# A transformer block on one core: the prologue cut per head and per tile, weight casts moved from ScalarE to GpSimd, and layernorm transposes moved to another PSUM bank

### What does this kernel compute?

```python
mod = silu(c) @ W_mod + b_mod
sh_msa, sc_msa, g_msa, sh_mlp, sc_mlp, g_mlp = split(mod, 6)
x = x + g_msa * attention(layernorm(x) * (1 + sc_msa) + sh_msa, W_qkv, W_out, b_out)
x = x + g_mlp * (gelu((layernorm(x) * (1 + sc_mlp) + sh_mlp) @ W1 + b1) @ W2 + b2)
# attention: qkv = x @ W_qkv; softmax(q k^T / 8) v per head; @ W_out + b_out
```

### What does the change do?

- Loads: x of batch 0 is issued ahead of the condition vector; W_qkv comes in three groups, head pair 0, head pair 1 and the rest (before: pairs 0 and 1 together, then the rest); x of batch 1 is issued after head pair 0.
- Prologue: normalised tiles are transposed one by one; column half 0 is modulated and cast on ScalarE and gets its low part on GpSimd; column half 1 is done wholly on VectorE; the first projections of K and Q are made in the order in which their parts come; five transposes of the identity, whose result nobody reads, are put between the transposes and the projections. The statistics of batch 1 go to the prologue.
- Weights: ScalarE makes only the high parts of W_qkv for pairs 0 and 1; all later high parts, of W_qkv and of `wrest`, are cast by GpSimd, at other pairs than before.
- Layernorm of batches 1 to 3: normalised one pair earlier for batches 1 and 2; transposes write `ps_proj` after the third score tile and after K was copied out (before: `ps_vals`, ahead of the third score tile); ScalarE modulates after its first high half, and GpSimd instead of ScalarE casts the high part; the next Q projection waits for the modulation.

```diff
@@ -181,9 +181,8 @@
...
         x_loaded = [sem(f"x_loaded{b}") for b in range(B)]
-        wqkv_loaded = [sem("wqkv_first_loaded"), sem("wqkv_loaded")]
+        wqkv_loaded = [sem("wqkv_first_loaded"), sem("wqkv_second_loaded"), sem("wqkv_loaded")]
         wrest_loaded = [sem(f"wrest{i}_loaded") for i in range(3)]
-        wrest_hi_ready = sem("wrest_hi_ready")
         bmod_loaded = sem("bmod_loaded")
...
@@ -198,6 +197,12 @@
...
         gates_loaded = [sem("gates_first_loaded"), sem("gates_loaded")]
+        first_xn_ready = sem("first_xn_ready")
+        first_xn_turned = sem("first_xn_turned")
+        first_mod1_ready = [sem(f"first_mod1_ready{c}") for c in range(DC)]
+        first_hi_ready = [sem(f"first_hi_ready{c}") for c in range(DC)]
+        first_lo_ready = [sem(f"first_lo_ready{c}") for c in range(DC)]
+        wqkv_first_lo_ready = sem("wqkv_first_lo_ready")
         xn_ready = sem("xn_ready")
...
@@ -250,14 +255,20 @@
         FIRST = 18
+        WARM = 5
         BODY = 6
-        WQKV_PARTS = {0: (2, 3), 1: (4,), 2: (5,), 3: (6,), 4: (7,)}
+        WQKV_PARTS = {0: 3, 1: 4, 2: 5, 3: 6, 4: 7}
         LN_PARTS = {4: (1, 0), 5: (1, 1), 12: (2, 0), 13: (2, 1), 14: (3, 0), 15: (3, 1)}
-        NORMALISE = {2: 1, 11: 2, 12: 3}
-        MOMENTS = {0: (4, 5, 6, 7), 5: (8, 9), 6: (10, 11), 7: (12, 13), 8: (14, 15)}
-        WREST_FIRST = 5
+        NORMALISE = {1: 1, 10: 2, 12: 3}
+        MOMENTS = {3: (8, 9), 4: (10, 11), 5: (12, 13), 6: (14, 15)}
+        WREST = {6: 0, 7: 1, 8: 2, 9: 3, 13: 4, 14: 5, 15: 6, 16: 7, 17: 8, 18: 9, 19: 10, 20: 11}
+        def ln_part(j):
+            b, c = LN_PARTS[j]
+            return DC * (b - 1) + c
...
@@ -294,13 +305,17 @@
...
             gate_store = nc.dram_tensor("gate_store", (B, 2 * D), F32).ap()
+            sp.dma_start(x_of[0], x_tiles[:, 0, :, :]).then_inc(x_loaded[0], 16)
             sp.dma_start(cond_sb, cond).then_inc(cond_loaded, 16)
-            sp.dma_start(x_of[0], x_tiles[:, 0, :, :]).then_inc(x_loaded[0], 16)
             sp.dma_start(wmod_raw[:, :, 0:2 * D], wmod_dram[:, :, 0:2 * D]).then_inc(wmod_loaded[0], 16)
...
                 sp.dma_start(bmod_col[:, :], b_mod.rearrange("(k p) -> p k", p=P)).then_inc(bmod_loaded, 16)
-            for c in range(DC):
-                sp.dma_start(wqkv_dst[:, c, :, 0:2 * P], wqkv_dram[:, c, :, 0:2 * P]).then_inc(wqkv_loaded[0], 16)
+            for h in range(2):
+                for c in range(DC):
+                    sp.dma_start(wqkv_dst[:, c, :, h * P:(h + 1) * P],
+                                 wqkv_dram[:, c, :, h * P:(h + 1) * P]).then_inc(wqkv_loaded[h], 16)
+                if h == 0:
+                    sp.dma_start(x_of[1], x_tiles[:, 1, :, :]).then_inc(x_loaded[1], 16)
             sp.dma_start(wmod_raw[:, :, 2 * D:6 * D], wmod_dram[:, :, 2 * D:6 * D]).then_inc(wmod_loaded[1], 16)
...
@@ -308,10 +323,8 @@
...
                     sp.dma_start(bias_raw[part:part + 1, g, :], b_row.rearrange("(a n) -> a n", a=1)).then_inc(small_loaded, 16)
-            sp.dma_start(x_of[1], x_tiles[:, 1, :, :]).then_inc(x_loaded[1], 16)
             for c in range(DC):
-                sp.dma_start(wqkv_dst[:, c, :, 2 * P:], wqkv_dram[:, c, :, 2 * P:]).then_inc(wqkv_loaded[1], 16)
+                sp.dma_start(wqkv_dst[:, c, :, 2 * P:], wqkv_dram[:, c, :, 2 * P:]).then_inc(wqkv_loaded[2], 16)
             for i, (raw, w, n) in enumerate(((wout_raw, W_out, PAIRS), (w1_raw, W1, DC), (w2_raw, W2, FC))):
...
@@ -384,19 +397,36 @@
...
-            def wrest_part(i, quarter):
+            def both_parts(raw, hi, lo, n, done):
+                nc.gpsimd.tensor_tensor(raw, raw, w_scale[:, :].to_broadcast([P, n]) if len(raw.shape) == 2 else
+                                        w_scale[:, :].unsqueeze(2).to_broadcast([P, *raw.shape[1:]]), ALU.mult).then_inc(weight_step, 1)
+                step[0] += 1
+                pool.wait_ge(weight_step, step[0])
+                nc.gpsimd.tensor_copy(hi, raw).then_inc(weight_step, 1)
+                step[0] += 1
+                pool.wait_ge(weight_step, step[0])
+                nc.gpsimd.tensor_tensor(lo, raw, hi, ALU.subtract).then_inc(done, 1)
+            def wrest_part(n):
+                i, quarter = n // 4, n % 4
                 raw, hi, lo = ((wout_raw, wout_hi, wout_lo), (w1_raw, w1_hi, w1_lo), (w2_raw, w2_hi, w2_lo))[i]
-                n = PAIRS * D // 4
-                part = slice(n * quarter, n * (quarter + 1))
-                hi, lo = (w[:, :, :].rearrange("p c n -> p (c n)")[:, part] for w in (hi, lo))
-                pool.wait_ge(wrest_hi_ready, 4 * i + quarter + 1)
-                low_part(raw[:, part], hi, lo, n, wrest_ready)
+                w = PAIRS * D // 4
+                part = slice(w * quarter, w * (quarter + 1))
+                hi, lo = (a[:, :, :].rearrange("p c n -> p (c n)")[:, part] for a in (hi, lo))
+                pool.wait_ge(wrest_loaded[i], 16)
+                both_parts(raw[:, part], hi, lo, w, wrest_ready)
...
-                pool.wait_ge(wqkv_hi_ready, h)
-                low_part(wqkv_raw[:, :, h, :], wqkv[:, 0, :, h, :], wqkv[:, 1, :, h, :], None, wqkv_lo_ready)
+                raw, hi, lo = wqkv_raw[:, :, h, :], wqkv[:, 0, :, h, :], wqkv[:, 1, :, h, :]
+                if h == 1:
+                    pool.wait_ge(wqkv_hi_ready, 2)
+                    low_part(raw, hi, lo, None, wqkv_lo_ready)
+                else:
+                    pool.wait_ge(wqkv_loaded[2], 16 * DC)
+                    both_parts(raw, hi, lo, None, wqkv_lo_ready)
...
@@ -445,12 +475,21 @@
...
-            def modulated_lo(b, c):
-                n = b * DC + c
+            def split_modulated(j):
+                b, c = LN_PARTS[j]
+                n = ln_part(j)
+                pool.wait_ge(mod1_ready, n + 1)
+                nc.gpsimd.tensor_copy(xnT_hi[:, c, b, :], mod1[:, 0, :]).then_inc(xnT_hi_ready, 1)
                 pool.wait_ge(xnT_hi_ready, n + 1)
...
                                         ALU.subtract).then_inc(xnT_lo_ready, 1)
+            pool.wait_ge(first_hi_ready[0], 1)
+            nc.gpsimd.tensor_tensor(xnT_lo[:, 0, 0, :], mod1[:, 0, :], xnT_hi[:, 0, 0, :],
+                                    ALU.subtract).then_inc(first_lo_ready[0], 1)
+            wqkv_part(1)
+            wqkv_part(2)
...
@@ -462,15 +501,14 @@
...
                     split_outputs(j - 3, early)
-                if early:
-                    for h in WQKV_PARTS.get(j, ()):
-                        wqkv_part(h)
-                    if j in LN_PARTS:
-                        modulated_lo(*LN_PARTS[j])
-                    if 0 <= j - WREST_FIRST < 12:
-                        wrest_part((j - WREST_FIRST) // 4, (j - WREST_FIRST) % 4)
-                    if j in NORMALISE:
-                        normalise(NORMALISE[j])
+                if j in LN_PARTS:
+                    split_modulated(j)
+                if j in WQKV_PARTS:
+                    wqkv_part(WQKV_PARTS[j])
+                if j in WREST:
+                    wrest_part(WREST[j])
+                if j in NORMALISE:
+                    normalise(NORMALISE[j])
...
@@ -483,28 +521,31 @@
...
-            def wqkv_part(h0, h1):
-                nc.scalar.activation(wqkv[:, 0, :, h0:h1, :], wqkv_raw[:, :, h0:h1, :], ACT.Copy,
-                                     scale=WS).then_inc(wqkv_hi_ready, 1)
-            def modulate(b, c, made):
-                n = b * DC + c
-                slot = c if b == 0 else 0
+            def wqkv_hi_part(h):
+                act.wait_ge(wqkv_loaded[h], 16 * DC)
+                nc.scalar.activation(wqkv[:, 0, :, h, :], wqkv_raw[:, :, h, :], ACT.Copy, scale=WS).then_inc(wqkv_hi_ready, 1)
+            def modulated(b, c, made):
+                return nc.scalar.activation(mod1[:, 0, :], made, ACT.Identity, bias=modT[:, c, b:b + 1],
+                                            scale=modT[:, DC + c, b:b + 1])
+            def modulate(j):
+                n = ln_part(j)
                 act.wait_ge(xn_turned, n + 1)
-                if b > 0:
+                if n > 0:
                     act.wait_ge(xnT_lo_ready, n)
-                nc.scalar.activation(mod1[:, slot, :], made, ACT.Identity, bias=modT[:, c, b:b + 1],
-                                     scale=modT[:, DC + c, b:b + 1]).then_inc(mod1_ready, 1)
-                act.wait_ge(mod1_ready, n + 1)
-                nc.scalar.activation(xnT_hi[:, c, b, :], mod1[:, slot, :], ACT.Copy).then_inc(xnT_hi_ready, 1)
-            act.wait_ge(wqkv_loaded[0], 16 * DC)
-            wqkv_part(0, 2)
+                modulated(*LN_PARTS[j], ps_proj[:, :]).then_inc(mod1_ready, 1)
+            wqkv_hi_part(0)
             act.wait_ge(modT_ready, 1)
-            for c in range(DC):
-                modulate(0, c, ps_turn[:, c, :])
+            act.wait_ge(first_xn_turned, 2 * QT - 1)
+            modulated(0, 0, ps_turn[:, 0, :]).then_inc(first_mod1_ready[0], 1)
+            act.wait_ge(first_mod1_ready[0], 1)
```

(136 more changed lines are left out.)

### What does the profiler show before the change?

How to read it: one execution, slowest core, us unless ns; L and a number is a source line. 1 busy time by engine, 2 the same in 40 slices (tenths; PEclk the granted TensorE clock), 3 DMA queues, 4 the chain that set the end, 5 groups by cost and what they waited for, 6 DMA issues and landing times.

```text
span 582.9 us, 10710 instructions
## 1 busy us (share of the span) xinstructions
PE 485.4 (83%) x3402; PEld 248.2 (43%) x3402; DVE 460.0 (79%) x833; ACT 437.4 (75%) x954; POOL 285.6 (49%) x315
## 2 busy tenths in 40 slices
PE   3866888888784877988888888888859899999987
PEld 3232233333331333333333333333328668695936
DVE  5499988999997778899999999999971664465551
ACT  3487899999996889999999999999970352616170
POOL 0185686976768697677547475375642000000000
PEclk9998899999999899899999999999999999999999
DMA  8987779899999479899999999998999001000001
GB/s 278 336 146 144 182 144 163 149 171 176 167 181 177 77 141 159 133 189 182 164 183 176 180 178 180 179 180 171 179 182 259 32 1 37 2 28 8 18 19 38
DMA packets 284452, 82.93 MB, mean 142 GB/s; under 512 B 273380, under 2 KB 282356, under 8 KB 284408
## 3 DMA queue, kind: packets, MB, share of 16 engines
q1 hardware_dynamic: 284408, 82.38, 73.1%
HBM read 13.13 MB, written 2.11 MB: 26 GB/s over the span
## 4 chain that ended last, share of the span: by engine, by line
DVE 35%; PE 31%; issue 17%; ACT 10%; POOL 3%; DMA 2%; SPq 1%; DVEq 0%; ACTq 0%; POOLq 0%
DVE gates L807 21%; DVE neg_max L793 8%; PE ps_scores L1036 4%; ACT r L533 4%; PE ps_scores L945 4%; PE ps_scores L943 4%; PE ps_scores L944 4%; PE ps_vals L1011 3%; ACT ps_scores L523 2%; PE ps_proj L943 2%; PE ps_proj L944 2%; PE ps_proj L945 2%; POOL r L433 2%; PE ps_vals L943 1%; PE ps_vals L944 1%
## 5 line engine op out<-in xcount | busy, mean ns | idle before, releaser
L807 DVE SCALAR_TENSOR_TENSOR gates<-ps_scores,recip,r 128x512 f16<-128x512 f32 x256 | 176.7, 742 | 8.2 <-ACT r L533 8.0
L523 ACT ACTIVATE ps_scores<-ps_scores,neg_max 128x512 f32<-128x512 f32 x256 | 172.1, 683 | 10.2 <-DVE neg_max L793 9.8
L533 ACT ACTIVATE r<-ps_scores,recip 128x512 f16<-128x512 f32 x256 | 159.5, 707 | 16.7 <-DVE recip L799 16.4
L793 DVE TENSOR_REDUCE neg_max<-ps_scores 128x2 f32<-128x1024 f32 x128 | 153.1, 1212 | 16.1 <-PE ps_scores L1036 15.9
L1036 PE MATMUL ps_scores<-r 64*128 64x512 f16 x768 | 105.9, 384 | 59.2 <-DVE gates L807 53.7
L1011 PE MATMUL ps_vals<-r,v_hi 128*64 128x512 f16 x512 | 92.0, 397 | 5.9 <-ACT r L542 3.4
L1036 PEld LDWEIGHTS ps_scores<-r 64*128 64x128 f16 x768 | 28.2, 94 | 126.3 <-DVE gates L807 95.9
L405 POOL TENSOR_TENSOR r<-r 128x512 f16<-128x512 f32 x62 | 71.6, 1155 | 5.0
L403 POOL CAST r<-r 128x512 f16<-128x512 f32 x62 | 38.3, 617 | 68.3 <-DVE r L782 34.6
L523 ACT ACTIVATION_READ_ACCUMULATOR ps_scores<-ps_scores,neg_max 128x1 f32 x256 | 59.0, 230 | 0.0
L1011 PEld LDWEIGHTS ps_vals<-r,v_hi 128*64 128x64 f16 x512 | 30.8, 112 | 53.2 <-issue 27.3
(11 more groups left out here) (130 smaller groups left out, 891.7 us busy)
## 6 DMA issues: line engine op xcount, KB each, us to landing
r<-in_L_cond_W_qkv_dram SPq DMA_DIRECT2D x2, 1152.0 KB, 8.9
r<-in_x_dram SPq DMA_DIRECT2D x4, 512.0 KB, 4.3
r<-in_L_cond_W_dram SPq DMA_DIRECT2D x2, 1024.0 KB, 13.1
r<-r SPq DMA_TRANSPOSE x128, 3.4
r<-gates SPq DMA_TRANSPOSE x128, 3.4
out_dram<-wqkv SPq DMA_DIRECT2D x8, 256.0 KB, 2.2
wqkv<-in_x_dram SPq DMA_DIRECT2D x1, 1536.0 KB, 9.0
r<-in_L_cond_W_mod_dram SPq DMA_DIRECT2D x1, 1024.0 KB, 6.3
```

The lines of the kernel that those rows point to most:

```text
L523: e = nc.scalar.activation(made[:, h, :], made[:, h, :], ACT.Exp, bias=neg_max[:, qt, h:h + 1], accum_out=sums[:, m % 2, qt, h:h + 1])
L533: ins = nc.scalar.activation(probs_hi[:, qt, h, :], ps_scores[slot(m, qt)][:, h, :], ACT.Copy, scale=recip[:, qt, h:h + 1])
L793: nc.vector.tensor_reduce(neg_max[:, qt, :], ps_scores[slot(m, qt)][:, :, :], AX.X, ALU.max, negate=True).then_inc(max_ready, 1)
L807: ins = nc.vector.scalar_tensor_tensor(out=probs_lo[:, qt, h, :], in0=ps_scores[slot(m, qt)][:, h, :], scalar=recip[:, qt, h:h + 1], in1=p ...
```

### What were the times without the change?

| what | value |
|---|---|
| time before, median of 3 | 587.69 us (587.53 to 588.94) |
| the profiled execution: its time, its span | 584.72 us, 582.9 us |
| busy: PE / DVE / ACT / POOL | 83% / 79% / 75% / 49% |
| 0 to 35 us: PE, DVE, ACT, POOL busy | 20.7, 20.8, 17.8, 6.7 us |
| 60 to 180 us, the same | 100.5, 112.7, 112.8, 92.0 us |
| 180 to 220 us, the same | 26.9, 29.7, 30.4, 33.4 us |
| 300 to 420 us, the same | 104.5, 115.9, 113.4, 70.7 us |
| split of 128x512 on GpSimd: cast, subtraction | 0.62 us, 1.16 us |
| a head pair's W_qkv part (128x768) on GpSimd: scaling, subtraction | 1.47 us, 1.64 us |

### What was expected?

Bounds taken: the serial prologue up to the first scores, and the 18 head pairs' chain through ScalarE, VectorE and TensorE's waits for VectorE. Gains of 21.5 us, 18.5 after GpSimd's loss, off 587.7 gave 569 us, range 562 to 578.

### Did it help?

The edit saved 2.8% of the run time.

The changed kernel takes 570.6 us (median of 4 runs, 568.1 to 571.5) against 587.6 us of the kernel before (587.0 to 588.9): a ratio of 0.972, 95% interval 0.968 to 0.977, about 17 us less. The two profiled executions took 570.9 and 584.7 us, so the traces account for 13.8 us; both kernels scatter by some microseconds from run to run.

A forecast was written before the change was run, and what follows sets the result against it.

The forecast's parts named there:

- the 18.5 us forecast: Whole kernel: 21.5 us of gains, less what is lost again to GpSimd, leaves 18.5 us off 587.7.
- Prologue, 2.5 us less: Up to the first scores: 2 us off the start, 1.5 from TensorE's faster pace, about 1 given back to Newton steps.
- Pairs 1 to 5, 7.5 us less: Pairs 1 to 5 lose ScalarE's weight casts, half the layernorm work and VectorE's statistics: about 1.5 us each, 7.5.
- Pairs 6 to 11, 1 us less for a lost cast on ScalarE: Pairs 6 to 11 lose a 0.6 us cast, worth 0.2 us each, 1 us together.
- Pair 12, 6.5 us less: Pair 12: ScalarE's 5.50 us idle behind GpSimd's 4.82 us normalisation, now two pairs earlier, goes; 6.5 us with what follows.
- Pairs 13 to 15, 4 us less: Pairs 13 to 15 lose the ScalarE wait and cast, 1.3 us each, 4 us.
- 3 us back to a fuller GpSimd that delivers splits late: Head pairs: a fifth of their gains lost again to GpSimd, with roughly 11 to 14 us of work in its fullest pairs.

### Why the prediction of 569 us came out near the measured 570.6 us, with one term of the wrong sign

The prediction was 569 us (562 to 578) from 587.7; measured were 570.6 us from 587.6. ScalarE copies V once per head pair, so the copies give every pair's length. By them the changed kernel gained 2.5 us in the prologue, 7.6 in pairs 1 to 5, minus 8.2 in pairs 6 to 11, 7.4 in pair 12, 6.5 in pairs 13 to 15, then 0.5 more up to the last pair and minus 2.6 behind it: 13.7 us between the two traces, while the medians lie 17.0 us apart.

That the total came within 2 us is luck in part. By the traces the 18.5 us forecast are 4.8 too many: pairs 6 to 11 came out 9.2 us worse than forecast and the stretch behind the last pair 2.6, against 3.4 us more from pairs 12 to 15, 3 us set aside for another loss, and 0.6 elsewhere. The execution of the kernel before that was traced was also 2.9 us faster than its median.

**The main cause of the gain is that two preparations no longer stand in front of the scores and transposes.** The first is the layernorm statistics of batch 1, chains of small VectorE operations at the ends of head pairs 0 to 2, which moved to the prologue (it goes with a normalisation of batch 1 one pair earlier): with these alone put back the changed kernel took 576.1 instead of 570.6 us, and pairs 2 and 3 grew from 12.2 and 12.0 to 16.3 and 14.8 us. In the kernel before, operations of this chain that take 0.16 us alone lasted up to 1.16 us, each until the GpSimd operation beside it had ended (52.99 against 52.97 us here):

```profile
51.98 1.01 DVE L695 SCALAR_TENSOR_TENSOR newton<-newton,var 128x4 f32<-128x4 f32 x1
```

```profile
51.81 1.16 POOL L405 TENSOR_TENSOR v_lo<-r,v_hi 128x512 f16<-128x512 f32 x1
```

The second is the layernorm input of batches 1 to 3. The kernel before spent 19.9 us in pair 12, where ScalarE idled 5.5 us for transposes held by GpSimd's 4.8 us normalisation, and 14.1 to 14.6 us in pairs 13 to 15; the changed one takes 12.1 to 12.5 us in each. With only the transposes, the modulation and its cast in their old place the six pairs that carry them grew by 1.0 to 1.4 us each, 7.3 together, and the kernel took 574.8 us; so pair 12 keeps 6.2 of its 7.4 us without that move. With the statistics of batches 2 and 3 two pairs later and the normalisation of batch 2 one pair later, pair 12 took 15.2 us: that much of it, 2.7 us, is the earlier statistics and normalisation. The rest of pair 12, 3.5 us, and the 2.5 us of the prologue, were read from the traces alone.

Step by step:

- *Prologue, 2.5 us less: 2 by an earlier start, 1.5 by TensorE's faster pace after the filler transposes, 1 given back to the Newton steps.* Right in the sum, with smaller parts at both ends: the first scores start 2.6 us earlier, the copy of V of pair 0 2.5 us. The projections start 1.25 us earlier and pass from 0.43 to 0.21 us per matmul after the first few, which is worth 1.8 us; 0.45 us go back between the last of them and the first scores. That the filler transposes cause the faster pace was not tried.
- *Pairs 1 to 5, 7.5 us less, put down to three things together: ScalarE's weight casts, half of the layernorm work and VectorE's statistics.* The size was right (7.6 us), and of the three causes one was wrong. With the W_qkv casts of pairs 0 to 4 back on ScalarE the gaps of pairs 1 to 5 stayed within 0.3 us and the kernel took 568.2 us, no slower. ScalarE had slack: between 32 and 97 us it waited 6.5 us for VectorE's reciprocals and maxima in the changed kernel, and 4.3 us with the casts back. So the casts carried nothing. Pairs 2 and 3 gained 5.8 us, and lose it again with VectorE's statistics put back; pairs 4 and 5 gained 2.2 us, and lose it with the layernorm transposes, modulation and cast put back; pair 1 grew by 0.4 us.
- *Pairs 6 to 11, 1 us less for a lost cast on ScalarE.* This is the step that failed, with the wrong sign: they took 8.2 us more, all of it in pairs 8 to 10. The forecast had no term for VectorE's statistics meeting GpSimd's work, though the trace of the kernel before shows such waits at pair 1. The statistics of batches 2 and 3 moved from the ends of pairs 9 to 11, where a cast on ScalarE held GpSimd's weight part back until after VectorE's chain, to those of pairs 7 to 9, where GpSimd, now making its own casts, starts its weight part at once. A small VectorE operation that starts during a GpSimd operation then lasts until that one has ended, 0.5 to 1.0 instead of 0.17 us. Without the Newton steps (batches 2 and 3 are then normalised by a first guess), and with GpSimd's work unchanged, the kernel took 561.6 us and the gaps before pairs 9 and 10 fell from 14.25 and 17.03 to 12.4 and 11.8 us. With the statistics at their old pairs it took 566.0 us, and pairs 8 to 11 took 49.3 instead of 57.3; with the weight parts of pairs 7 to 9 done elsewhere it took 563.4 us. The gaps are the firmer evidence: 2.1 to 2.8 us of each of these three differences lie behind the last pair in the traces, where nothing was edited.
  The timeline of the kernel before shows the old order at pair 10: the chain is over, unheld, before the weight part starts, which waited 2.38 us for ScalarE's cast. At pair 11 only the first of six operations was held, to 0.67 us.

```profile
168.73 0.17 DVE L695 SCALAR_TENSOR_TENSOR newton<-newton,var 128x8 f32<-128x8 f32 x1
```

```profile
170.32 1.04 POOL L381 TENSOR_TENSOR r<-r,w_scale 128x512 f32<-128x512 f32 x1 [2.38 <-ACT w_hi L555]
```

- *Pair 12, 6.5 us less, as GpSimd's normalisation no longer holds the transposes.* Right in mechanism and nearly in size, 7.4 us. The forecast has the normalisation two pairs earlier; the edit moves it by one.
- *Pairs 13 to 15, 4 us less for a wait and a cast of ScalarE.* Under-sized, 6.5 us: about 3.3 us are the place of transposes, modulation and cast; the other 3.2 us were not taken apart. The casts of weights are a candidate here, as they are not in pairs 1 to 5: ScalarE is busy 35.4 of 36.4 us in these three pairs of the changed kernel, and 39.1 of 42.9 us in the kernel before, where it cast a weight part in each.
- *3 us back to a fuller GpSimd that delivers splits late.* It was said to be a fifth of the pair gains, which is 3.8 us of 19; 3 were taken. Some time was lost by its new work, but not in that way. In the slow gaps between 121 and 166 us GpSimd itself waited 14.2 us for VectorE and TensorE, and others waited for it 0.7 us. What it cost is the time in which it held VectorE. So engines do not wait for each other only through semaphores, as the description of the kernel has it: no semaphore lies between these operations.

The Trainium skill, page "SBUF — State Buffer", section "Who interferes with whom", says that VectorE and GpSimd share one pair of ports, that a VectorE instruction in a two-port mode and a GpSimd instruction exclude each other, as do one with two SBUF inputs and a GpSimd instruction that reads SBUF, and that the second to start waits for the whole of the first. The traces agree, to 0.03 us at each end: `tensor_tensor`, `scalar_tensor_tensor` and `tensor_scalar` with all operands in SBUF were held (whether the `tensor_scalar` was in a two-port mode no trace shows), while the row maximum from PSUM (1.21 us) and the low half with one operand in PSUM (0.74 us) took their usual time beside GpSimd.

A delay of VectorE can cost more than itself, when TensorE idles and then runs slower. In the changed kernel TensorE was busy 2.2 of the 5 us from 150 us, and the granted clock of the next 5 us was 0.50, its level of 1.2 GHz; twelve value products took 2.70 us. The six Newton operations of pair 9 took 3.9 us, 2.7 of them held by GpSimd; the gap that holds them is 5.2 us longer than without them (17.03 against 11.83). With the W_qkv casts back on ScalarE the same six operations took 3.2 us, TensorE stayed at a granted clock of 1.00, and from the next scores to the next copy of V it took 8.1 us instead of 9.6: so about 1.5 of the 5.2 us come with the lower clock. The page "TensorE: Matmul & The Clock Gate", section "HAM oscillation — how this bites in real kernels", of the Trainium skill describes this: idle gaps between bursts of matmuls let the clock fall, and each burst then starts slow. The changed kernel's trace agrees.

The lower level also accounts for the 2.6 us lost behind the last pair. The burst of 24 value products that follows the last copy of V by 2.8 us took 5.33 us in the changed kernel's trace and 2.78 us in that of the kernel before, here second, with the same work:

```profile
418.17 5.33 PE ps_vals L1045 x24
```

```profile
434.54 2.78 PE ps_vals L1011 x24
```

The idle time alone does not decide it: TensorE waited 3.07 us ahead of this burst in both, and was busy 1.93 of the 5 us before it in both, and only in the changed kernel was the granted clock of the next 5 us 0.50. What else decides stays open. Which burst starts slow shifts with small changes of timing: with the W_qkv casts moved, the gap before pair 10 became 2.25 us shorter, though nothing was edited near it. So differences of 2 to 3 us between two variants, the 2.4 us by which the casts on ScalarE look better among them, are not settled here as effects of an edit. What the casts of W_out, W1 and W2 on GpSimd bring by themselves, and what the changed order of loads brings, was not tried.

### What carries over to other kernels?

Small VectorE operations in SBUF are cheap by the row (0.17 us), but in a chain of them on the path, beside a busy GpSimd, each can last to the end of a GpSimd operation: here 3.9 us for six. Put such a chain where nothing waits for VectorE or where GpSimd is idle, and before moving work to GpSimd ask which of VectorE's SBUF-only operations it will meet. Moving the W_qkv casts off a busy ScalarE gained nothing, because in those pairs ScalarE was not the engine that the others waited for; the gaps of one operation per pair, compared pair by pair, show where time goes when the sum hides an 8 us loss between two gains.

### What was not expected of the hardware?

The cost of holding was expected neither in size nor in its exactness: operations of 0.17 us lasted up to 1.46 us, each ending 0.01 to 0.03 us after the GpSimd operation that it met. Reciprocals of 128x2 in SBUF were not held: one starting at 149.86 us inside a GpSimd operation took 0.15 us. And leaving out nine small operations whose own time is about 1.5 us (nine times 0.17) took 7.1 us out of the two gaps that held them: their own time, the time in which they were held, and the time that TensorE then lost at its lower level. The granted clock of the profiled execution was 0.997 without them and 0.972 with them, though not all of that is theirs, as the burst behind the last pair also ran at the upper level.
